# One-hot compares of a graph layer: two 512-column VectorE instructions joined into one of 1024

### What does this kernel compute?

```python
h = (x_flat @ W_gat).reshape(M, HEADS, NUM_EXPERTS)          # 4 heads x 4 experts
a_src = (h * att_src).sum(-1)
a_dst = (h * att_dst).sum(-1)
e = jax.nn.leaky_relu(a_src[src] + a_dst[dst], negative_slope=0.2)
e_max = jax.ops.segment_max(e, dst, num_segments=M)
ee = jnp.exp(e - e_max[dst])
denom = jax.ops.segment_sum(ee, dst, num_segments=M)
alpha = ee / (denom[dst] + 1e-16)
msg = h[src] * alpha[:, :, None]
agg = jax.ops.segment_sum(msg, dst, num_segments=M)
```

### What does the change do?

In `one_hot`, the loop over halves of 512 columns goes: for each of the eight node tiles one compare covers all columns of the call, 1024 (or 512 in the fourth call) where there were two of 512. Elements, operands, waits and the signal stay as they were; the order goes from halves outside, tiles inside, to tiles alone.

```diff
 
                 dve.wait_ge(pick_all_set, chunk_count(it, b, BATCHES, min(2 * w + 2, BATCHES) + 2))
                 dve.wait_ge(picked, chunk_count(it, b, BATCHES, (1, 2, 4, 6)[w]))
-                for at in range(0, hot_of(w), BATCH * P):
-                    for t in range(K_TILES):
-                        ins = ts(pick_hot[w % 2][t][:, at:at + BATCH * P], pick_all[w % 2][:, at:at + BATCH * P], node[:, t:t + 1], ALU.is_equal)
+                for t in range(K_TILES):
+                    ins = ts(pick_hot[w % 2][t][:, 0:hot_of(w)], pick_all[w % 2][:, 0:hot_of(w)], node[:, t:t + 1], ALU.is_equal)
                 ins.then_inc(pick_hot_set, 1)
```

### Where does the old version spend its time?

One profiled execution on the slowest core, in us unless ns is written; L12 is line 12 of the kernel. 1 busy time (PEld: TensorE's weight loads), 2 busy tenths in 40 slices (PEclk: granted clock), 3 DMA queues, 4 the chain that ended last, 5 costly groups with the idle time before them and its releaser, 6 DMA issues.

```text
span 2557.3 us, 33957 instructions
## 1 busy us (share of the span) xinstructions
PE 1163.6 (45%) x12439; PEld 981.5 (38%) x12439; DVE 1877.1 (73%) x3127; ACT 681.3 (27%) x696; POOL 1716.6 (67%) x1690
## 2 busy tenths in 40 slices
PE   4652000001011000000104499588988989989486
PEld 2221000001001000000003255378988988889466
DVE  8887678998779989886307500158989988989556
ACT  1110004344435444443201011222222222222221
POOL 0005777777777777777777577777777777777370
PEclk9775555555555555555555555579999999999657
DMA  9502113333233333334321707112222222222101
GB/s 341 191 1 69 48 36 130 104 99 101 83 102 100 101 101 101 103 100 135 85 50 37 89 7 193 24 13 39 30 38 30 26 38 30 27 38 26 30 10 34
DMA packets 138178, 187.94 MB, mean 73 GB/s; under 512 B 77629, under 2 KB 96255, under 8 KB 131439
## 3 DMA queue, kind: packets, MB, share of 16 engines
q1 hardware_dynamic: 83958, 122.34, 14.7%
q0 software_dynamic: 54080, 63.61, 14.5%
HBM read 98.53 MB, written 87.32 MB: 73 GB/s over the span
## 4 chain that ended last, share of the span: by engine, by line
POOL 40%; DVE 29%; issue 16%; PE 12%; DMA 1%; ACT 1%; DVEq 1%; POOLq 0%; SPq 0%; ACTq 0%
POOL arena L751 36%; DVE arena L1391 13%; DVE arena L1394 9%; PE psum L1077 5%; DVE arena L2007 3%; POOL d_adseed L841 2%; DVE arena L1956 2%; PE psum L1038 2%; PE psum L1050 2%; POOL d_qseed L775 2%; PE psum L1124 1%; PE psum L1155 1%; DMA arena<-in_x 1%; DVE arena L1941 0%; PE psum L927 0%
## 5 line engine op out<-in xcount | busy, mean ns | idle before, releaser
L1391 DVE TENSOR_TENSOR arena<-arena 128x512 f32<-128x512 f32 (+17 forms) x1331 | 766.3, 615 | 214.6 <-DMA arena<-d_ac,arena 65.8
L751 POOL DMA_INDIRECT arena<-in_kv,arena x640 | 662.0, 1034 | 195.1 <-issue 195.1
L751 POOL DMA_INDIRECT arena<-d_h,arena x668 | 643.3, 963 | 203.6 <-issue 203.6
L1077 PE MATMUL psum<-arena 128*128 128x128 bf16 x10080 | 607.8, 224 | 28.7 <-issue 10.6
L1077 PEld LDWEIGHTS psum<-arena 128*128 128x128 bf16 x10080 | 597.3, 100 | 32.5 <-issue 28.2
L874 PE MATMUL psum<-arena 128*128 128x128 f32 (+3 forms) x402 | 92.0, 399 | 1027.5 <-DVEq L1467 800.6
L874 PEld LDWEIGHTS psum<-arena 128*128 128x128 f32 (+3 forms) x402 | 70.6, 207 | 1050.0 <-DVEq L1467 815.7
L1394 DVE TENSOR_SCALAR arena<-arena 128x512 bf16<-128x512 f16 (+8 forms) x1067 | 332.5, 372 | 35.1 <-DVE arena L2007 11.0
L1391 DVE TENSOR_TENSOR arena<-psum,arena 128x512 f32<-128x512 f32 (+2 forms) x179 | 141.9, 800 | 220.9 <-PE psum L1038 202.6
L751 POOL DMA_INDIRECT arena<-d_adst,arena x40 | 54.4, 1360 | 222.3 <-DVEq L1638 210.4
L1038 PEld LDWEIGHTS psum<-arena 128*128 128x128 f32 x512 | 113.7, 328 | 146.9 <-issue 110.5
(11 more groups left out here) (189 smaller groups left out, 1488.5 us busy)
## 6 DMA issues: line engine op xcount, KB each, us to landing
d_gs<-arena SPq DMA_DIRECT2D x32, 768.0 KB, 3.4
d_as<-arena SPq DMA_DIRECT2D x20, 1152.0 KB, 4.5
d_qseed<-arena SPq DMA_DIRECT2D x5, 4096.0 KB, 31.4
arena<-d_qseed SPq DMA_DIRECT2D x20, 1024.0 KB, 5.1
arena<-d_h,arena POOLq DMA_INDIRECT x668
arena<-in_kv,arena POOLq DMA_INDIRECT x640, 2.6
d_adseed<-arena SPq DMA_DIRECT2D x1, 4096.0 KB, 29.2
arena<-in_w_blocks SPq DMA_DIRECT2D x1, 2304.0 KB, 20.9
```

What stands on the lines that cost most here:

```text
L751: return pool.indirect_dma_start(out, None, table, bass.IndirectOffsetOnAxis(index[:, t:t + 1], 0))
L1077: last = nc.tensor.matmul(ps[2 + turn_of(b, m)][:, k * PICK_W:(k + 1) * PICK_W], pick_hot[m // 2 % 2][t][:, (m % 2 * BATCH + k) * P:(m % 2 ...
L1391: return V.tensor_tensor(o, a_, b_, op)
```

### What were the times without the change?

| | before |
|---|---|
| time, median of 3 runs | 2559.14 us (2555.58 to 2559.34) |
| the profiled execution, its own time | 2559.14 us |
| its span in the profile | 2557.3 us |
| VectorE (DVE) busy | 1877.1 us, 73% |
| GpSimd (POOL) busy | 1716.6 us, 67% |
| TensorE (PE) busy | 1163.6 us, 45% |
| ScalarE (ACT) busy | 681.3 us, 27% |
| mean granted TensorE clock | 0.657 |

### Faster or slower?

Slower: a run takes 0.79% more time than it did.

The change makes the kernel 0.8% slower: 2578.48 us in the median (2577.85 to 2585.97) against 2559.24 us for the kernel before in the same rounds, a ratio of 1.0079 with a 95% interval of 1.0059 to 1.0098.

What follows compares the result with a forecast made beforehand. The prediction took VectorE's compares to give way to GpSimd's gathers as the chunk loop's pace after about 12 us; with the tail moving along, 2559.1 less 11.5 gave 2547.6 us, forecast as 2548, between 2543 and 2557.

Steps and rivals of the forecast that it cites:

- the three engines were nearly level: Chunk loop of the graph layer: over fourteen chunks, 646.48 us, VectorE busy 581.21 us, TensorE 584.47; GpSimd's 36 gathers a chunk take 45.5.
- GpSimd never waited: Chunk loop: GpSimd issues gathers without waiting, one per 1.263 us, and sets the pace once the loop ends about 12 us earlier.
- the loop could end only some 12 us earlier: Loop end: last gathered rows there about 2375.2 us, last chunk's scan starting at 2387.17, so only about 12 us to win.
- The allowance of 2.4 us: Loop end: last gather starts at 2371.82 us and takes 1.06; its rows should be there some 2.4 us later.
- the joined compares save VectorE 1.9 to 3.7 us a chunk: `one_hot` compares: 24 pairs a chunk become single ones, saving 80 to 155 ns a pair, 28 to 56 us over 15 chunks.
- The 306 ns: `one_hot` compares: sixteen 16-bit ones of 512 columns back to back take 4.89 us, 306 ns each; joined, 512 more cost 150 to 225.
- the gathers keep their pace: Chunk loop: row gathers stay at one per 1.263 us, 45.5 us for the 36 of a chunk, beside the longer compares.
- the strongest way to the other side: Chunk loop: longer 16-bit compares hold up GpSimd's gathers, giving about 2569 us; slower had chance 0.05.
- The 40 ns: Chunk loop gathers, in the slower case: 40 ns more on each of 540 gathers, 22 us.
- The chance of 0.05: Whole kernel: chance given to slower, beside 0.78 for faster by over 0.2% and 0.17 for within 0.2%.

### Why was the prediction wrong?

The prediction was 2548 us, between 2543 and 2557; measured were 2578.48 us.

**The cause.** The row gathers that GpSimd issues in the chunk loop became 60 ns longer (540 of them, 960 to 1020 ns, 32.4 us together), because GpSimd is held up while VectorE runs 16-bit compares of 1024 columns one directly behind another, and the gathers then ended the loop. Gathers that overlap the compares take 1.163 us, where they took 0.956 before; all others take 0.967. With the compares cut back to 512 columns in the new order, the gathers took 0.961 us and the kernel 2557.66 us; with 1024 columns and a reduction of 0.2 us before each compare, 0.966 us and 2561.37 us. With 34 gathers a chunk in place of 36 the changed kernel took some 40 us less, all that 30 gathers take in it.

**The sum, as it came out.** The last gather of the loop ended at 2372.88 us before and at 2406.28 after, 33.4 us later: 32.4 from the longer gathers, and 1.0 because the loop began that much later. A chunk's first scan on VectorE (L1932, in `edge_scores`) waits for a copy on ScalarE, and that for the chunk's gathered rows. The last one starts 1.88 us behind the end of the last gather where it has to wait for it (2406.28 to 2408.16 in the changed kernel). In the kernel before that would have been 2374.76 us, and it started at 2387.17, so there was room of 12.4 us. 33.4 less 12.4 is 21.0 us, and the scan starts at 2408.16 where it was 2387.17. The span grew by 19.6 us, as the end of the kernel behind the loop gave some of it back.

**Step by step.**
- That the three engines were nearly level, that GpSimd never waited, and that the loop could end only some 12 us earlier before the gathers set the pace: right. The gathers did become the pace. The allowance of 2.4 us from the end of the last gather to its rows stood in no row; the copy that waits for them starts 1.65 us behind it in the changed kernel, and the room was 12.4 us.
- That the joined compares save VectorE 1.9 to 3.7 us a chunk, 28 to 56 us in all: right for the joining itself, but partly by luck, and the busy time fell by more than that. With no gather in their way, compares of 512 columns follow each other every 0.26 us and those of 1024 every 0.40. That is 0.12 to 0.13 us a pair, some 3 us a chunk and 45 us in all. The forecast took 306 ns for the 512 columns and 150 to 225 for the same columns in a longer compare; both were too high (260 and some 135), and the errors cancelled. The 306 ns held waits besides: 173 of the 840 compares took over 0.44 us in place of 0.34. Such waits of the compares come to some 34 us before and some 7 after, so 27 of the 75 us were no saving. They were waits that passed from VectorE to GpSimd. The end of the loop would have been forecast the same with either figure, since the room allowed for 12 us whatever the saving.
- That the gathers keep their pace, 1.263 us a piece with their issue and the last one at 2371.82 us: wrong, and this step turned the sign. I took a rate read beside 512-column compares and kept it beside longer ones, on an engine that I had just named as the next to set the pace. They went to 1.325 us, so 36 of them take 47.7 us a chunk where the loop before had taken 46.2.
- The prediction did name this as the strongest way to the other side, longer compares that hold up the gathers, with 40 ns each and a time of 2569 us. The mechanism was the one that came. The 40 ns stood in no row; it was 60, with which the same sum gives 2579. The chance of 0.05 that I gave it was far too low. The trace before had the hint in its single compares, 0.55 us in place of 0.34: the two engines were already waiting for each other.

**Where VectorE's gain went.** The first chunks of the loop show it. These first scans stood 42.6 us apart, then 44.6, while the gathers had still a lead; after that they stood 47.0 to 48.2 us apart but for the last two, against 46.2 before. VectorE's gain all turned into waits for gathered rows: 86.5 us in 14 waits.

**Which property of the compares.** Not the length of one alone: with a short reduction of 0.2 us before each, the 1024-column compares cost the gathers almost nothing (0.966 us), with one before every second compare 0.987, without any 1.021. And 768 and 256 columns in turn, without a break, gave 0.967. What the loss goes with is compares of 1024 columns that follow each other directly.

Who waits changes, more than how much is waited in the two engines together. The waits of the compares are estimates from single records, each against what a compare takes with no gather beside it; the gathers are the 540 times the change of their mean:

| | compares wait, in all | gathers longer than before, in all | VectorE busy less, in all |
|---|---|---|---|
| before | 34 us | 0 us | 0 us |
| 1024, a small reduction before each | 33 us | 3 us | 1 us |
| 1024, a small reduction before every second | 18 us | 14 us | 38 us |
| the change | 7 us | 32 us | 75 us |

By the Trainium skill, SBUF — State Buffer, section "Who interferes with whom", VectorE in a two-port performance mode and GpSimd share one pair of ports, and whoever issues first has it for the whole instruction while the other blocks. The trace agrees in that each side was seen to wait, the gather up to 0.74 us (1.68 against 0.94) and the compare 0.21 us. The longest wait of a gather is more than the 0.48 us of one compare, so it was held more than once or passed over; these runs do not tell which. That it is this pair of ports was not isolated here. Compares of the two-input kind, 1024 columns without a break, waited for some 5 us in all and made the gathers 10 us longer than before. That is 15 us in sum, where each row of the table has 32 to 39, so the kind of instruction seems to count; but these compares also take 0.63 us each, and no run kept the time of a compare and changed its kind alone. How the chip decides who goes first, how short a break would do, and what 768 columns without the 256 between them would cost stay open.

### What carries over to other kernels?

Before making one engine faster beside a second that is nearly level with it, ask whether the second keeps its pace beside the new instructions, and price that before the saving: here 12 us of room was all that the faster engine could win, and 60 ns on each of 540 gathers cost 32. Where VectorE runs long rows of fast 16-bit instructions beside gathers that GpSimd issues, look at single gathers beside them and away from them in the trace, and join instructions only as long as the gathers beside them keep the time that they have alone; 768 and 256 columns in turn won 0.3% where 1024 lost 0.8%. Look at VectorE's single instructions too: if some take longer than the rest, it is already waiting for the other engine, and part of what the change seems to save is that wait handed over. A short instruction between long compares protected the gathers here, and cost VectorE all that the joining had saved.

### What did the runs show of the hardware that was not expected?

- With no gather in their way, compares from float16 to bf16 follow each other every 0.26 us at 512 columns and every 0.40 us at 1024, and take 0.34 and 0.48 us each.
- Who waits flips with what stands between the compares. With a short reduction before each of them, 137 of the 360 long compares took over 0.1 us longer (0.68 in place of 0.47), in step with gathers 1.25 us apart that kept their 0.94 us. Without it 5 of the 360 did, and gathers took up to 1.68 us.
- A two-input compare of 1024 columns on float16 and bf16 data also made the first gather that starts beside a row of them longer: 44 of 60 took 1.03 to 1.47 us, 30 of them 1.15 to 1.32. The following ones took 0.94 to 1.04. The compares themselves were hardly held up, 0.67 to 0.74 us each.
